# First projections moved into the one block of all later stages, and GpSimd's residual sums kept to the looped feed-forward steps

## What was changed

The bodies of the first block become functions that the engines call at the head of the second block, so that one block is left. ScalarE ends its first part with a small exponential, and TensorE waits for the last query eviction by name. GpSimd's sums leave the written-out steps: tiles 0 to 7 are added in the loop of the first pass and tiles 8 to 15 in the loop of the second; the wait for the normalized rows stands once per pass, and VectorE's weighted sums wait for their own pass's tiles alone.

```diff
-        with nc.Block() as block:
-            @block.sync
-            def _(sp):
...
+        def sp_start(sp):
...
+        def pool_start(pool):
...
+            pool_ctx(pool, 0, 0, True)
+            pool.wait_ge(s_cx, 2)
+            pool_mask(pool, 0, 0, True)
+            split(2, wo_r, wo_h, wo_l)
+            pool.wait_ge(s_qe, DT)
+            pool_q(pool, 0, 0, True)
+        def dve_start(dve):
...
+        def act_start(act):
...
             act.wait_ge(s_qe, DT * NCH)
+            act.activation(warms[:, 3:4], epsb[:], ACT.Exp)
+        def pe_start(pe):
...
             pe.wait_ge(s_pw, 4)
             pe_item(pe, 0, -1, 0)
             pe_item(pe, 0, -1, 1)
+            pe.wait_ge(s_qe, DT * NCH)
...
             @block.sync
             def _(sp):
+                sp_start(sp)
                 sp_cross(sp)
...
             @block.gpsimd
             def _(pool):
+                pool_start(pool)
                 pool_cross(pool)
...
                 def add(n, row):
 
-                    pool.wait_ge(s4_xn, n + 1)
                     settle(pool)
                     t = tok[:, bass.ds(n, 1), :].rearrange("p a n -> p (a n)")
                     pool.tensor_tensor(t, t, xn4_rows[:, bass.ds(row, 1), :].rearrange("p a n -> p (a n)"),
                                        ALU.add).then_inc(s4_tk, 1)
-                sums = {2: (0,), 3: (1,), FF - 4: (2,), FF - 3: (3,), FF - 2: (4, 5), FF - 1: (6, 7)}
...
+                    if isinstance(f, int) and f == DEEP - 1:
+                        pool.wait_ge(s4_xn, CH * (2 * q + 2))
                     split_low(pool, n, e)
-                    if q == 0 and not isinstance(n, int):
+                    if not isinstance(f, int):
                         pool.wait_ge(s5_gl, n - 1)
-                        add(n + CH, n)
-                    if isinstance(n, int) and n in sums:
-                        pool.wait_ge(s5_gl, n - 1)
-                        for t in sums[n]:
-                            add(t, CH * SLOT_OF[t // CH] + t % CH)
+                        first, second = SLOT_OF[2 * q:2 * q + 2]
+                        add(f + (2 * CH * q - DEEP), (f - e) * (second - first) + (CH * first + e - DEEP * (second - first)))
...
                 def weighted(q, tiles):
                     dve.wait_ge(s4_sg, 1)
-                    dve.wait_ge(s4_tk, G)
+                    dve.wait_ge(s4_tk, TPC * (q + 1))
...
             @block.vector
             def _(dve):
+                dve_start(dve)
                 dve_cross(dve)
...
             @block.scalar
             def _(act):
+                act_start(act)
                 act_cross(act)
...
             @block.tensor
             def _(pe):
+                pe_start(pe)
                 pe_cross(pe)
```

More of the change, by code:

```diff
@@ L560, in perceiver_layer @@
         s3_sd, s3_rs, s3_cu, s3_xn = sem("p3_sd"), sem("p3_rs"), sem("p3_cu"), sem("p3_xn")
-        with nc.Block() as block:
-            @block.sync
-            def _(sp):
[L568 to L572, removed]
-                for t in range(CH):
-                    sp.dma_start(tok[:, t, :], xt[:, t, :]).then_inc(s_x0[t], 16)
-                for k in range(DT):
[L577 to L600, removed]
-                for k in range(DT):
[L603 to L714, removed]
-                    for mt in range(DT):
[L716 to L720, removed]
-                    if c + 1 < NCH:
-                        high(c + 1, 2)
-                        high(c + 1, 3)
-                act.wait_ge(s_qe, DT * NCH)
-            @block.tensor
[L727 to L731, removed]
-                    for t in range(CH):
-                        ins = pe.transpose(bank[k][:, t * P:(t + 1) * P], xn[:, t, k * P:(k + 1) * P], ident[:])
-                    ins.then_inc(s_tr, 1)
-                pe.wait_ge(s_id, 2)
-                for t in range(CH):
-                    pe.wait_ge(s_xn, t + 1)
-                    for k in range(DT):
-                        ins = pe.transpose(bank[k][:, t * P:(t + 1) * P], xn[:, t, k * P:(k + 1) * P], ident[:])
-                        if t == CH - 1:
-                            ins.then_inc(s_tr, 1)
-                for c in range(NCH):
-                    for k in range(DT):
-                        if c == 0:
-                            pe.wait_ge(s_wl, k + 1)
-                        pe.wait_ge(s_lo, DT * c + k + 1)
-                        for mt in range(DT):
-                            if c >= 1 and k == 0:
-                                pe.wait_ge(s_qe, DT * (c - 1) + mt + 1)
-                            for w, y in ((wq_h, xnT_h), (wq_h, xnT_l), (wq_l, xnT_h)):
-                                ins = pe.matmul(bank[4 + mt][:], w[:, k, mt * P:(mt + 1) * P], y[:, k, :],
-                                                start=(k == 0 and w is wq_h and y is xnT_h),
-                                                stop=(k == DT - 1 and w is wq_l))
-                            if k == DT - 1:
-                                ins.then_inc(s_qm, 1)
-                        if k < DT - 1:
-                            ins.then_inc(s_q, 1)
-                        if c + 1 < NCH and k >= 1:
-                            transpose(c + 1, k - 1)
-                    if c + 1 < NCH:
-                        transpose(c + 1, DT - 1)
-                pe.wait_ge(s_pw, 4)
-                pe_item(pe, 0, -1, 0)
-                pe_item(pe, 0, -1, 1)
@@ new lines, in sp_start, with weights, tokens @@
+        def sp_start(sp):
+            def weights(i, r, w):
+                sp.dma_start(r[:], w.rearrange("(t p) n -> p t n", p=P)).then_inc(s_wkv[i], 16)
+            def tokens(c):
+                sp.dma_start(tok[:, c * CH:(c + 1) * CH, :], xt[:, c * CH:(c + 1) * CH, :]).then_inc(s_x[c], 16)
+            for t in range(CH):
+                sp.dma_start(tok[:, t, :], xt[:, t, :]).then_inc(s_x0[t], 16)
+            for k in range(DT):
+                sp.dma_start(wq_r[:, k, :], wq[k * P:(k + 1) * P, :]).then_inc(s_w[k], 16)
+            tokens(1)
+            weights(0, wk_r, wk)
+            weights(1, wv_r, wv)
+            tokens(2)
+            sp_context(sp, 0, 0, True)
+            tokens(3)
+            weights(2, wo_r, wo)
+            sp_context(sp, 0, 1, True)
@@ new lines, in pool_start, with split @@
+        def pool_start(pool):
+            pool.memset(ident[:], 0.0).then_inc(s_id, 1)
+            pool.memset(epsb[:], LN_EPS).then_inc(s_eps, 1)
+            pool.wait_ge(s_id, 1)
+            pool.affine_select(out=ident[:], in_=ident[:], compare_op=ALU.not_equal, fill=1.0, base=0,
+                               pattern=[[-1, P]], channel_multiplier=1).then_inc(s_id, 1)
+            def split(i, r, h, l):
+                pool.wait_ge(s_wkv[i], 16)
+                pool.tensor_scalar(h[:], r[:], 1.0, None, ALU.mult).then_inc(s_pw, 1)
+                pool.wait_ge(s_pw, 2 * i + 1)
+                pool.tensor_tensor(l[:], r[:], h[:].bitcast(F32), ALU.subtract).then_inc(s_pw, 1)
+                pool.wait_ge(s_pw, 2 * i + 2)
+            for k in range(DT):
+                pool.wait_ge(s_wh, k + 1)
+                pool.tensor_tensor(wq_l[:, k, :], wq_r[:, k, :], wq_h[:, k, :].bitcast(F32),
+                                   ALU.subtract).then_inc(s_wl, 1)
+                pool.wait_ge(s_wl, k + 1)
+            split(0, wk_r, wk_h, wk_l)
+            split(1, wv_r, wv_h, wv_l)
+            pool_ctx(pool, 0, 0, True)
[4 more added lines that the diff above has]
+            pool_q(pool, 0, 0, True)
@@ new lines, in dve_start, with statistics, variances, factors @@
+        def dve_start(dve):
+            def statistics(n):
+                c, t = n // CH, n % CH
+                dve.wait_ge(s_x[c] if c else s_x0[t], 16)
+                dve.bn_stats(stats[:, t, :], tok[:, n, :]).then_inc(s_st, 1)
+            def variances(first, last):
+                for n in range(first, last):
+                    dve.wait_ge(s_st, n + 1)
+                    if n >= CH:
+                        dve.wait_ge(s_rs, n // CH + 1)
+                    dve.bn_aggr(mv[:, n % CH, :], stats[:, n % CH, :]).then_inc(s_var, 1)
+            def factors(i, t):
+                dve.wait_ge(s_sd, i + 1)
+                factor = rstd if i < 2 else bank[0]
+                if i >= 2:
+                    dve.reciprocal(factor[:, t], rstd[:, t])
+                dve.reciprocal(rstd[:, t], rstd[:, t]).then_inc(s_rc, 1)
+                dve.wait_ge(s_rc, i + 1)
+                dve.scalar_tensor_tensor(out=shift[:, t], in0=mv[:, t, 0], scalar=-1.0, in1=factor[:, t],
+                                         op0=ALU.mult, op1=ALU.mult).then_inc(s_rs, 1)
+            def low(c, k):
+                dve.wait_ge(s_hi, DT * c + k + 1)
+                dve.tensor_tensor(xnT_l[:, k, :], bank[k][:], xnT_h[:, k, :].bitcast(F32),
+                                  ALU.subtract).then_inc(s_lo, 1)
+            statistics(0)
+            statistics(1)
```

(110 more changed lines are left out.)

## The program it belongs to

```python
x = x + xattn(layernorm(x), ctx_768, mask, Wq, Wk, Wv, Wo)   # 16 heads, 512 context rows of 384 per batch
x = x + attn(layernorm(x), wq, wk, wv, wo)                   # 16 heads, rotary, causal over 64 tokens
h = layernorm(x)
scores = h @ w_router                                        # (32, 64)
top_scores, top_idx = top_k(scores, 32)                      # half of the tokens of each batch
sel = take(h, top_idx)
y = gelu(sel @ W1 + b1) @ W2 + b2                            # 512 -> 2048 -> 512
x = x + scatter_add(h, top_idx, sigmoid(top_scores) * y)     # every token gets h, chosen ones get y too
```

## Baseline

| | |
|---|---|
| median of three runs | 1350.44 us |
| the profiled execution | 1350.28 us, span 1348.5 us |
| TensorE busy | 1329.0 us (99%) |
| VectorE busy | 683.4 us (51%) |
| ScalarE busy | 728.6 us (54%) |
| GpSimd busy | 545.6 us (40%) |
| mean granted TensorE clock | 0.999 |

### One profiled run, no edit

The page is one execution under the profiler, slowest core; times in us unless marked ns, Lnnn a source line. Parts: engine busy times, 40 slices in busy tenths (PEclk is TensorE's granted clock), DMA queues, the critical chain, the costliest instruction groups (busy, mean ns, idle before and its releaser), DMA issues.

```text
span 1348.5 us, 33372 instructions
## 1 busy us (share of the span) xinstructions
PE 1329.0 (99%) x13124; PEld 1049.4 (78%) x13124; DVE 683.4 (51%) x1685; ACT 728.6 (54%) x1411; POOL 545.6 (40%) x284
## 2 busy tenths in 40 slices
PE   7999999999999999999999999999999999999998
PEld 6877777777777777777777777777888888887786
DVE  4244544545454444545545445446665678756323
ACT  5456656566566656656566566665333356633231
POOL 6552432332242233234224224655444345576342
PEclk9999999999999999999999999999999999999999
DMA  7011010111111111111110103010000001232241
GB/s 259 26 60 32 30 58 25 33 37 46 33 33 51 33 33 51 33 33 35 49 33 25 58 25 126 14 57 1 2 1 0 0 2 65 95 109 79 79 140 63
DMA packets 39333, 66.20 MB, mean 49 GB/s; under 512 B 4208, under 2 KB 8560, under 8 KB 39280
## 3 DMA queue, kind: packets, MB, share of 16 engines
q1 hardware_dynamic: 38848, 64.67, 14.7%
q10 hardware_dynamic: 432, 0.79, 0.2%
HBM read 61.25 MB, written 4.19 MB: 49 GB/s over the span
## 4 chain that ended last, share of the span: by engine, by line
PE 91%; DVE 2%; ACT 1%; issue 1%; POOL 0%; POOLq 0%; DVEq 0%
PE psum L205 39%; PE psum L963 10%; PE psum L253 8%; PE psum L1900 6%; PE psum L1551 6%; PE psum L223 5%; PE psum L241 5%; PE psum L978 3%; PE psum L262 3%; PE psum L996 1%; PE psum L988 1%; PE psum L1006 1%; PE psum L1526 1%; PE psum L1032 0%; PE psum L1037 0%
## 5 line engine op out<-in xcount | busy, mean ns | idle before, releaser
L303 ACT ACTIVATE PT<-psum 128x512 f32<-128x512 f32 x256 | 153.2, 598 | 226.6 <-PE psum L253 226.6
L290 ACT ACTIVATE prob<-prob,nmx 128x512 f32<-128x512 f32 x256 | 182.5, 714 | 94.4 <-DVE nmx L345 94.4
L359 DVE COPY V<-psum 128x512 f32<-128x512 f32 x128 | 88.5, 692 | 229.7 <-PE psum L205 229.7
L345 DVE CUSTOM_DVE_ANT_0 prob<-psum,mbias 128x512 f32<-128x512 f32 x256 | 165.4, 684 | 67.1 <-PE psum L223 67.1
L296 ACT ACTIVATE prob<-prob,rinv 128x512 f32<-128x512 f32 x256 | 182.5, 713 | 0.0
L492 POOL TENSOR_SCALAR ctx_a<-ctx_r 128x1536 fp32r<-128x1536 f32 x16 | 65.4, 4088 | 265.4 <-PE psum L205 265.2
L492 POOL TENSOR_SCALAR ctx_b<-ctx_r 128x1536 fp32r<-128x1536 f32 x16 | 65.4, 4089 | 252.4 <-PE psum L205 235.5
L253 PEld LDWEIGHTS psum<-ident,prob 128*128 128x128 f32 x1024 | 127.4, 141 | 34.8 <-issue 1.3
L253 PE MATMUL psum<-ident,prob 128*128 128x128 f32 x1024 | 153.2, 272 | 0.6 <-ACT PT L303 0.4
L205 PE MATMUL psum<-wv_h,ctx_b 128*128 128x512 f32 x384 | 144.4, 417 | 0.0
L205 PE MATMUL psum<-wv_h,ctx_a 128*128 128x512 f32 x384 | 142.2, 412 | 1.2 <-DVE K L359 1.2
(11 more groups left out here) (217 smaller groups left out, 2813.0 us busy)
## 6 DMA issues: line engine op xcount, KB each, us to landing
ctx_r<-in_ctx SPq DMA_DIRECT2D x32, 768.0 KB, 4.5
w_r<-in_L_ffn_W SPq DMA_DIRECT2D x64, 256.0 KB, 2.8
xres<-in_x SPq DMA_DIRECT2D x16, 256.0 KB, 2.6
out<-tok SPq DMA_DIRECT2D x13, 256.0 KB, 3.1
tok<-in_x SPq DMA_DIRECT2D x3, 1024.0 KB, 11.9
mask<-in_mask_BxS_bf SPq DMA_DIRECT2D x32, 64.0 KB, 4.1
tok<-in_x SPq DMA_DIRECT2D x4, 256.0 KB, 3.6
wq_r<-in_L_xattn_Wq SPq DMA_DIRECT2D x4, 256.0 KB, 5.3
```

The source lines that it names most:

```text
L290: act.activation(prob[:, r, :], prob[:, r, :], ACT.Exp, bias=nmx[:, r:r + 1], scale=-1.0, accum_out=rsum[:, r:r + 1]).then_inc(s_ex, 1)
L303: act.activation(PT[:, r, :, :].rearrange("p k n -> p (k n)"), T_bank, ACT.Copy).then_inc(s_Pt, 1)
L345: dve.tensor_tensor_reduce(prob[:, r, :], S_bank[r], mbias[:, b, :], 1.0, 3.0e38, ALU.add, ALU.min, nmx[:, r:r + 1]).then_inc(s_mx, 1)
L359: dve.tensor_copy(item_place(q, m), KV_bank[m % 2]).then_inc(s_KVe, 1)
```

## Expected

TensorE, busy 1329.0 of 1348.5 us, was taken to bound the kernel; closing gaps of 1.16 + 1.2 + 0.6 = 3.0 us and some 0.3 us more gave 1347.1 us, between 1346.2 and 1348.4 us.

## Timing with the edit

About level: a run takes 0.31% less time than it did.

The changed kernel takes 1346.17 us (median of 8 runs, 1345.16 to 1347.05) against 1350.36 us for the kernel before (8 runs, 1349.36 to 1350.63): a ratio of 0.9969, with a 95% interval of 0.9960 to 0.9978, so 4.2 us less. The profiled execution took 1346.08 us, with a span of 1344.3 us.

The account below looks back on a forecast made before the run.

Parts of the forecast that it names:

- the key copies waited for the blocks to change: Block boundary: VectorE's first key copies start only after the blocks change; in one block TensorE's 1.16 us wait goes.
- the load of the exponential's table did not matter: Block boundary: the table load moves ahead of its use, but was not on the chain; the first exponential waits for scores.
- the sums held the router's dot products: Feed-forward first pass: dots take 1.79 us beside GpSimd's sums, 0.68 alone; without sums, waits of 1.2 and 0.6 us go.
- the weight splits may keep a part of the wait: Feed-forward first pass: GpSimd's weight splits still run beside VectorE and may keep a part of the waits; no size given.
- the sums in the second pass's loop cost nothing: Feed-forward second pass: moved sums meet the same pattern as the first pass's loop, where TensorE shows no wait.
- the 10.4 us that eight sums holding it up would have cost: Second pass, other side: sums slow VectorE's splits, TensorE waits 1.3 us for each; about 1358 us; slower given 0.05.
- The size of a gap: Boundary and feed-forward: the three TensorE waits, 1.16 + 1.2 + 0.6 = 3.0 us, plus some 0.3 us.
- 0.3 us for slow restarts: After the three gaps: an estimated 0.3 us more, the first matmul being longer, 0.50 us at the boundary against 0.39.
- The end of the program: Behind the last output transfer: the prediction has no term for a gain here.

## Review

### Why the prediction named the right waits and came out too small

**The main cause.** The kernel went from 1350.36 to 1346.17 us because three idle stretches of TensorE closed. Its work stayed the same, and its last matmuls moved 3.82 us forward in the traces; another 0.39 us went at the very end of the program. The first stretch stood at the boundary, where the first block ended and the second began: there TensorE waited for `K`, VectorE's first copy of the key projections out of PSUM. The other two stood in the feed-forward layer, where TensorE waited for `dg` (the router's scores as VectorE lays them out for the next product) and for `hid_l` (the low part of a step's hidden units). Both were late because VectorE's dot products with the router ("dots") were held by GpSimd's sums, its additions of the normalized rows to the token tiles. Merging the blocks alone measured 1.5 us less and moving the sums alone 2.3 us less. Putting two sums back beside the dots of the last chunk stretched that part of the feed-forward layer by 1.5 us, and one sum each at GpSimd's steps 2 and 3 by 0.9 us; the waits came back as they were, 1.2 us for `dg` with the former and 0.6 us for `hid_l` with the latter.

**That the key copies waited for the blocks to change: right.** The first copy of `K` is released by its matmuls at 66.44 us instead of by the new block at 68.82 us, and TensorE's wait of 1.16 us is gone.

**That the load of the exponential's table did not matter: half right, and the part that was missed is worth more than a microsecond.** Before, the load filled the gap at the head of the second block (68.69 us) and ended long before the first exponential at 76.02 us, so moving it gained nothing in itself. But in one block it no longer stands there by itself: with the small exponential left out it stood at 74.32 us, right before the first real one, and 1.2 us of the 1.42 us won at the boundary were lost again in that trace. The early exponential is what keeps most of the boundary's gain. The Trainium skill, page "ScalarE activation tables: per-element evaluation and per-set limits", section "Table sets in the compiler and the runtime", says that the back end places the loads block by block; these traces agree, at 68.69 us with two blocks and 74.32 us with one.

**That the sums held the router's dot products: right, and shown.** Beside the sums a dot took 1.79 us, alone 0.69 us, and with sums put back 1.79 us again. Beside 3.6 us of fills, in which GpSimd writes SBUF and reads nothing, dots stayed at 0.69 us. The Trainium skill, page "SBUF — State Buffer", section "Who interferes with whom", says that a VectorE instruction with two SBUF inputs contends with a GpSimd instruction that reads SBUF and not with one that only writes it; the 0.69 and 1.79 us agree. The same page of the Trainium skill, section "SBUF: two separate sides", says that the one that started first keeps the port for its whole length; the trace after the change agrees, where `dg`, begun at 1222.35 us behind a weight split of GpSimd's that ran from 1221.90 to 1224.57 us, ended at 1224.85 us.

**That the weight splits may keep a part of the wait: it did not come about.** A split still held `dg` for 2.50 us, but the dots ended so much sooner that it was done at 1224.85 us, 1.0 us before TensorE came to it.

**That the sums in the second pass's loop cost nothing: right.** TensorE has no wait in the second pass, and the 10.4 us that eight sums holding it up would have cost did not appear.

**The size of a gap: this step failed.** The sum was made of the idle times that the profile prints before the late instructions, 1.16 + 1.2 + 0.6 = 3.0 us, and 0.3 us for slow restarts. The leads that closing them gave are 1.42, 0.92 and 1.48 us, 3.82 us in all: some 0.27 us more for each gap, where the prediction had allowed 0.1. In an unbroken run matmuls of 512 columns start every 0.227 us though each is shown as 0.39 us long; an idle time counted from the shown end of the last one leaves out those 0.16 us, and the first matmul after a gap is slow by another 0.1 us (0.50 instead of 0.39 us). At the boundary the starts were 68.02 and 69.57 us apart before: 1.55 - 0.227 = 1.32 us, and 0.1 for the restart.

**The end of the program: put at nothing, and this carried the time out of the range.** The three gaps alone, at 3.82 us, would have given some 1346.5 us, inside the predicted 1346.2 to 1348.4 us. The measured 4.19 us is 0.37 us more, and 1346.17 us lies just under the range; the traces show where the rest went. From the last landing of an output to the end of the span it was 0.77 us in both kernels with two blocks (the kernel before, and the one with the sums alone moved) and 0.38 us in all six with one, whatever their sums. So merging the blocks took 0.39 us from the end as well as the wait at the boundary; what the engines do in that time, and why it is shorter, is not shown. Single times spread by more than this: TensorE's first wait, for the first normalized tokens, was between 7.2 and 8.7 us in the kernels profiled here, and the interval of the ratio (3.0 to 5.4 us less) holds 3.82 us too.

### What to carry to other kernels

Where TensorE is busy 99% of the time, look for its few named waits and price each by the distance of the starts of the matmuls around it less the normal spacing, not by the idle time printed. Keep GpSimd's two-input work out of the steps in which VectorE has short two-input work that TensorE is about to need; here the same sums in loop steps, and fills that only write in the same place, cost nothing. When two blocks become one, look where the table loads go: what stood for free at a block's head can end up in front of its first use. Look at the end of the program too, behind the last transfer, where no wait of TensorE shows what a block costs.

### What the runs showed of the hardware that was not expected

A late instruction can be held longer than what made it late. One sum at step 2 held a dot for 1.1 us; through that `dg` came after GpSimd's 2.4 us weight split had begun instead of before it, and was held for another 2.1 us (2.50 against 0.42 us). Of these 3.2 us TensorE saw 0.6 us as a wait, or 0.9 us between its matmuls.

The end of a program depends on its blocks: behind the last landing of an output it took 0.77 us with two blocks and 0.38 us with one, the same to 0.01 us in all eight kernels profiled.
